# An eigenvalue sweep inside a reflector loop: two of its products move to ScalarE, its selection is rewritten, and its operations stand in another order

## The chip, the cores and the metric

One Trainium2 chip, a program on eight of its cores. The metric is the device time of the slowest core, in microseconds, as a median over runs of the whole program. Each core has a TensorE (PE), a VectorE (DVE), a ScalarE (ACT), a GpSimd (POOL) and a SyncE, each with its own list of instructions, and the lists wait for each other by semaphores.

## The reference

The input x is 128 batches of 120 nodes by 512 features; adj is one symmetric 120 x 120 matrix. Layer normalisation and a relu come first, then a block on the graph's Laplacian, whose eigenvectors U mix the nodes; the result is added to x.

```python
degv = A.sum(axis=0) + A.sum(axis=1) - jnp.diagonal(A)
Lap = jnp.diag(degv) - A
Ln = dinv[:, None] * Lap * dinv[None, :]
_, U = jnp.linalg.eigh(Ln)
agg = jnp.einsum('vn,bvd->bnd', U, features)
h = jax.nn.relu(agg @ W1 + b1)
...
return jnp.einsum('nv,bvd->bnd', U, z) + z
```

Between the two stands a small attention over the nodes (three pointwise convolutions, two max-pools, a softmax, a batch norm). The eigenvectors' signs must be those of the reference's solver, which is why the kernel follows that solver's own steps on a part of the matrix.

## The kernel before

Each core computes 16 of the 128 batches; the eigendecomposition is done by every core, whole. It comes first and runs for most of the time:

- a tridiagonalisation by 118 reflectors (STEPS), the loop `for k in range(STEPS)` in the VectorE block. A step's chain goes round PE (matrix times vector), ACT (a square root `sq`, two scaled copies RPS and RXS), POOL (the update of the matrix that is left, LQ) and DVE, which has some 20 small instructions a step: `sgh`, `av`, `SG`, `yv`, `v1`, `SB`, `rv`, `um`, `dm`, `nw`, `x_`, `q1`, `q2`, `k2`, `qg`. They work on vectors that lie over the partitions, one element each;
- beside them, from step 40 on (SWEEP_AT), the **leaf sweeps**: 48 sweeps (SWEEPS) of an implicit QL iteration in its rational form on a 15 x 15 leaf of another tridiagonal matrix. A sweep is some 28 operations on one partition, 1 x 1 or 1 x 15 numbers each. The table SCHEDULE gives each a slot: a step has 12 places (SLOTS) at which `leaf_part(k, i)` is called, and a sweep takes two steps, half 0 and half 1. So a sweep's operations stand in DVE's list between the reflector's own, wherever the table puts them, and the order in the list is the order in which they start;
- 39 sweeps are done so. The last 9 stand in `late_sweeps`, whose slots are taken one by one between the instructions of a bisection of all 120 eigenvalues over 128 partitions (four instructions a cycle, lines 559 to 573). It first yields LATE_FROM empty slots. `leaf_signs` follows it;
- the names in LATE are operations of the previous sweep that stand in half 0 of the next one.

The names of a sweep that this text needs: S the sum of the new weights, rS its reciprocal, A1 a dot product, dp = A1 rS the mean, Ln = L rS the normalised weights, c the distances from the mean, c2 their squares, cL = c Ln, e2 and t3 dot products, rE and dlt from them, then a root on ACT, den, rden, ns, the new eigenvalue guesses o, their squares o2 and reciprocals rc2. nf is a flag (1 where the shift is taken to lie at an entry), f its opposite; thr a threshold for the kept weights, Lk = Ln where L is below thr, X1 = c2 f, X2 = rc2 nf + X1, and the next sweep's S sums L = Lk X2. Lines: S, A1, e2, t3 are the helper dot2 (L930, two instructions, a custom one and the read of its accumulator), rS 963, Lmax 969, Ln 972, dp 975, c 978, cL 981, c2 984, den 1000, o 1011, o2 1014, rc2 1017, nf 1020, f 1023, thr 1026, X1 1029, Lk 1032, X2 1035. Those of the reflector step: sgh 1143, av 1150, SG 1155, yv 1159, v1 1164, SB 1165, rv 1168, um 1173, dm 1180, nw 1184. On ACT: the sign 1759, the root 1764, the entries 1769 to 1772, of which 1770 writes e2s = e2 / EPS^2 for the flags; QT 1813 is the last step of the transform from the reflectors. On POOL, 1980 and 1989 subtract the two products from LQ.

A DVE operation that needs an earlier one of DVE waits for a semaphore that the earlier one raises at its end (`vector_step` in the reflector chain, `leaf_step` in the sweeps).

Of the kernel before, what the change touches and what calls it, by code (L numbers as in the profile page):

```python
# [18 lines left out]
ACT = mybir.ActivationFunctionType  # L19
# [13 lines left out]
SLOTS = 12  # L33


SCHEDULE = (("Lk X2", "S", "rS", "A1", "Ln dp", "", "", "c", "cL c2", "Lmax e2", "t3 rE", "dlt"),
            ("", "", "", "", "den", "", "", "rden", "ns", "o", "nf f o2", "thr X1 rc2"))
LATE = ("Lk", "X2")
LATE_FROM = 52
SWEEPS = 48  # L40

TRIED_FIRST, TRIED, TRIED_LAST = 10, 16, 8
# [57 lines left out]
def gnn_block(nc, x, adj, W1, b1, W2, b2, g_w, g_b, th_w, th_b, ph_w, ph_b, wo_w, wo_b,  # L100
              bn_gamma, bn_beta, bn_mean, bn_var, consts, out):
    _, at = shape_constants()
    with ExitStack() as ctx:
# [265 lines left out]
        def column(v, n):  # L369
            return v.rearrange("(n o) -> n o", o=1)  # L370

        t3_done, turns = {}, []
        turned = bank[5][:, 128:256]

        @block.sync
# [52 lines left out]
        def _(dve):  # L428
# [363 lines left out]
            def twisted(ch, n, e, an, refine, al, ends_too):  # L792
# [127 lines left out]

            (S, Lmax, base, A1_, rS, dp, e2, t3, rE, d_l, dlt, sd, d_m, dd, root, den, rden, ns, lmin, e2s) = (
                lf[:, 400 + i:401 + i] for i in range(20))
            Ln, c_, cL, c2, o2, rc2, X1, X2, Lk, q1_, q2_, q3_ = (
                lf[:, 48 + 16 * i:48 + 16 * i + LEAF] for i in range(12))
            LAM, W, L0 = (lf[:, 16 * i:16 * i + LEAF] for i in range(3))

# [24 lines left out]
            def leaf_step(name, s):  # L953


                nf, f, thr = nF[:, s:s + 1], RW[:, 0, s:s + 1], RW[:, 1, s:s + 1]
                o, o_was, L = o_(s), o_(s - 1), L_(s)
                if name == "S" and s > 0:
                    after("X2")
                    did("S", dot2(L, S, Lk, X2, init=1e-37))  # L960
                elif name == "rS":
                    after("S")
                    did("rS", dve.reciprocal(rS, S))
                elif name == "A1":
                    after("S")
                    did("A1", dot2(q3_, A1_, o_was, L))
                elif name == "Lmax":
                    after("S")
                    did("Lmax", dve.tensor_reduce(Lmax, L, AX, ALU.max))
                elif name == "Ln":  # L970
                    after("rS")
                    did("Ln", TT(Ln, L, wide(rS), ALU.mult))
                elif name == "dp":
                    after("A1", "rS")
                    TT(dp, A1_, rS, ALU.mult).then_inc(s_dp, 1)
                elif name == "c":
                    dve.wait_ge(s_dp, s + 1)
                    did("c", TT(c_, o_was, wide(dp), ALU.subtract))
                elif name == "cL":
                    after("c", "Ln")  # L980
                    did("cL", TT(cL, c_, Ln, ALU.mult))
                elif name == "c2":
                    after("c")
                    did("c2", TT(c2, c_, c_, ALU.mult))
                elif name == "e2":
                    after("cL")
                    did("e2", dot2(q1_, e2, cL, c_, init=1e-30))
                elif name == "t3":
                    after("cL", "c2")
                    did("t3", dot2(q2_, t3, cL, c2))  # L990
                    t3_done[s] = lc.n
                elif name == "rE":
                    after("e2")
                    did("rE", dve.reciprocal(rE, e2))
                elif name == "dlt":
                    after("t3", "rE")
                    STT(out=dlt, in0=t3, scalar=0.5, in1=rE, op0=ALU.mult, op1=ALU.mult).then_inc(s_lw, 1)
                elif name == "den":
                    dve.wait_ge(s_lr, s + 1)
                    did("den", STT(out=den, in0=root, scalar=sd, in1=dlt, op0=ALU.mult, op1=ALU.add))  # L1000
                elif name == "rden":
                    after("den")
                    did("rden", dve.reciprocal(rden, den))
                elif name == "ns":
                    after("rden")
                    if 2 * s > STEPS - SWEEP_AT:
                        dve.wait_ge(s_lb, 2 * s)
                    STT(out=ns, in0=rden, scalar=e2, in1=dp, op0=ALU.mult, op1=ALU.subtract).then_inc(s_ns, 1)
                elif name == "o":
                    dve.wait_ge(s_ns, s + 1)  # L1010
                    did("o", TS(o, o_was, ns, 1e-8, ALU.add, ALU.add))
                elif name == "o2":
# [24 lines left out]
            def sweep_part(j):

# [227 lines left out]
            def leaf_signs():  # L1266
# [464 lines left out]
        def _(act):  # L1731
# [43 lines left out]
            for k in range(STEPS):  # L1775
# [680 lines left out]
```

## Time and profile before

| | |
|---|---|
| median of three runs | 704.22 us (703.80 to 704.25) |
| the profiled execution, its own time | 703.82 us |
| its span, from the first to the last instruction, slowest core (5) | 702.0 us |
| spans of the eight cores | 699.1 to 702.0 us |
| busy: DVE, PE, POOL, ACT | 631.7, 400.3, 280.4, 247.8 us |
| the reflector steps with sweeps in them | from about 137 to 377 us |
| the bisection with the last sweeps | to about 421 us |
| main stage on the batches (PE) | from about 552 us to the end |

A row of the timeline gives an instruction's start, its duration, its engine and line, the operation with what it writes and reads, and the shape; in square brackets stands how long the engine had been idle before it and who released it, where that was long. DVE's instructions overlap in such rows: the next can start before the one in front of it has ended, so durations on one engine don't add up to the time that passes. Idle time that is shorter than a few tenths of a microsecond is not listed, and shows only as a longer distance between two starts.

### The profile page before, as it was taken

How to read it: one execution, taken by the hardware profiler on the slowest of the kernel's cores; microseconds unless marked ns; L12 is line 12 of the kernel's file. 1: busy time of each engine (PE TensorE's matmuls, PEld its weight loads, DVE VectorE, ACT ScalarE, POOL GpSimd, SP SyncE). 2: the span in 40 equal slices, each digit the busy share in tenths (PEclk: the TensorE clock that was granted, in tenths of full speed). 3: DMA queues.
4: the chain of work that ended last, by engine and by line, in shares of the span. 5: the costliest groups of instructions: out<-in, count | busy, mean ns of one | idle time of the engine just before them, and what ended most of it. 6: DMA issues, size and time to landing. Idle time of an engine off the chain costs nothing.

```text
span 702.0 us, 13951 instructions; the slowest of 8 cores (699.1 to 702.0 us)
## 1 busy us (share of the span) xinstructions
PE 400.3 (57%) x2444; PEld 320.9 (46%) x2444; DVE 631.7 (90%) x4706; ACT 247.8 (35%) x965; POOL 280.4 (40%) x1166
## 2 busy tenths in 40 slices
PE   4999766766554443332235001576100599999995
PEld 3887655655443333221124000464000378777774
DVE  6778999999999999999987999999989688888883
ACT  1222112233333333333332212697100155455542
POOL 1655554666655555555520001233100044444441
PEclk9999999999999999999999999988555599999998
DMA  4000000000000000000000000122000011121221
GB/s 95 1 2 2 0 2 1 2 2 1 3 2 2 1 1 3 2 1 2 2 0 1 1 0 15 56 86 71 0 0 0 0 30 57 56 58 56 61 69 42
DMA packets 9404, 13.87 MB, mean 20 GB/s; under 512 B 2666, under 2 KB 3298, under 8 KB 9315
## 3 DMA queue, kind: packets, MB, share of 16 engines
q1 hardware_dynamic: 9315, 12.97, 6.7%
q14 instruction: 69, 0.57, 0.3%
q8 instruction: 20, 0.33, 0.2%
HBM read 9.03 MB, written 3.93 MB: 18 GB/s over the span
## 4 chain that ended last, share of the span: by engine, by line
DVE 65%; PE 26%; issue 7%; ACT 2%; POOL 1%; POOLq 0%; DVEq 0%; ACTq 0%
PE bank L2315 10%; DVE yv L1159 3%; DVE bank L1150 2%; DVE F L1192 2%; DVE Qs L568 2%; DVE Qs L573 2%; DVE bank L1143 2%; DVE rq L559 2%; DVE bank L1180 2%; PE bank L2380 2%; DVE rq L565 2%; DVE q L1197 2%; DVE qg L1211 2%; DVE lf L930 2%; PE bank L2146 2%
## 5 line engine op out<-in xcount | busy, mean ns | idle before, releaser
L2171 PE MATMUL bank<-F,yv 119*119 119x2 f32 (+58 forms) x236 | 42.8, 250 | 103.8 <-DVE yv L1159 102.4
L1778 ACT ACTIVATE sq<-bank 119x1 f32<-119x1 f32 (+58 forms) x118 | 19.5, 166 | 228.3 <-PE bank L2163 228.3
L2171 PEld LDWEIGHTS bank<-F,yv 119*119 119x119 f32 (+58 forms) x236 | 32.6, 192 | 125.0 <-DVE yv L1159 124.9
L2146 PE MATMUL bank<-C,F 118*118 118x118 f32 (+58 forms) x236 | 53.4, 322 | 40.2 <-DVE F L1187 39.7
L2070 POOL TENSOR_TENSOR prn<-pr,rsum 128x512 f32<-128x512 f32 x32 | 33.2, 1057 | 55.8 <-DVE rsum L1688 55.8
L2146 PEld LDWEIGHTS bank<-C,F 118*118 118x118 f32 (+58 forms) x236 | 32.2, 191 | 49.9 <-DVE F L1187 48.5
L2154 PE MATMUL bank<-C,F 118*118 118x118 f32 (+58 forms) x236 | 51.4, 314 | 0.0
L1977 POOL TENSOR_TENSOR colp<-LQ,RPS 118x1 f32<-118x1 f32 (+58 forms) x117 | 21.9, 187 | 71.7 <-ACT RPS L1740 71.6
L2084 POOL TENSOR_TENSOR outL<-outA,outH 121x512 fp32r<-121x512 f32 x16 | 20.6, 1290 | 71.9 <-DVE outH L440 71.9
L2167 PE MATMUL bank<-F,LQ 119*119 119x1 f32 (+58 forms) x236 | 40.5, 240 | 0.0
L2184 PE MATMUL bank<-C,cols 118*118 118x1 f32 (+58 forms) x234 | 40.3, 240 | 0.1
L1748 ACT ACTIVATE RXS<-bank,qg 118x118 f32<-118x118 f32 (+58 forms) x118 | 35.6, 302 | 12.5 <-DVE qg L1211 11.5
L1965 POOL TENSOR_TENSOR xsb<-SB,F 119x1 f32<-119x1 f32 (+58 forms) x118 | 21.9, 186 | 41.3 <-DVE SB L1165 37.8
L1920 ACT ACTIVATE pr<-bank,nmax 128x256 f32<-128x256 f32 x64 | 29.5, 475 | 24.4 <-DVE nmax L1681 24.4
L2163 PE MATMUL bank<-F 119*119 119x4 f32 (+58 forms) x236 | 36.3, 223 | 2.0 <-DVE F L481 1.0
L2167 PEld LDWEIGHTS bank<-F,LQ 119*119 119x119 f32 (+58 forms) x236 | 37.2, 212 | 0.0
L2154 PEld LDWEIGHTS bank<-C,F 118*118 118x118 f32 (+58 forms) x236 | 36.8, 210 | 0.0
L2163 PEld LDWEIGHTS bank<-F 119*119 119x119 f32 (+58 forms) x236 | 34.3, 197 | 5.3 <-DVE F L481 1.3
L1740 ACT ACTIVATE RPS<-bank,F 118x118 f32<-118x118 f32 (+58 forms) x118 | 36.2, 306 | 0.9 <-PE bank L2146 0.6
L1989 POOL TENSOR_TENSOR LQ<-LQ,RXS 117x117 f32<-117x117 f32 (+58 forms) x118 | 36.1, 306 | 0.7 <-ACT RXS L1748 0.7
L2184 PEld LDWEIGHTS bank<-C,cols 118*118 118x118 f32 (+58 forms) x234 | 35.9, 208 | 0.4
L1980 POOL TENSOR_TENSOR LQ<-LQ,RPS 117x117 f32<-117x117 f32 (+58 forms) x118 | 35.8, 303 | 0.0
(572 smaller groups left out, 1714.5 us busy)
## 6 DMA issues: line engine op xcount, KB each, us to landing
xin<-in_x_dram SPq DMA_DIRECT2D x16, 240.0 KB, 2.9
xres<-in_x_dram SPq DMA_DIRECT2D x16, 240.0 KB, 3.1
out_dram<-res SPq DMA_DIRECT2D x16, 240.0 KB, 2.7
w_sb<-in_L_gnn_W_dram SPq DMA_DIRECT2D x2, 256.0 KB
C<-consts_dram SPq DMA_DIRECT2D x1, 326.0 KB, 4.2
gwb<-in_L_gnn_g_w_dram SPq DMA_DIRECT2D x1, 60.0 KB
thb<-in_L_gnn_th_w_dram SPq DMA_DIRECT2D x1, 60.0 KB
phb<-in_L_gnn_ph_w_dram SPq DMA_DIRECT2D x1, 60.0 KB
```

The costliest lines, as they stand in the source:

```text
L1740: act.activation(RPS[0:n, k % 2, 0:n], bank[0][0:n, 0:n], ACT.Copy, scale=F[0:n, 3 * k + 3:3 * k + 4]).then_inc(s_rx, 1)
L1748: act.activation(RXS[0:n, k % 2, 0:n], RX[k % 2][0:n, 0:n], ACT.Copy, scale=qg[0:n, k:k + 1]).then_inc(s_rx, 1)
L1980: pool.tensor_tensor(A1[r, r], A1[r, r], RPS[r, par, r], ALU.subtract).then_inc(s_Aq, 1)
L1989: pool.tensor_tensor(A1[r, r], A1[r, r], RXS[r, par, r], ALU.subtract).then_inc(s_A, 1)
L2070: pool.tensor_tensor(prn[:, half_, :], pr[:, half_, :], rsum[:, par, half_].unsqueeze(2).broadcast_to([P, DC // 2, HALF]), ALU.mult).then_ ...
L2146: mm(bank[0][0:n, 0:n], spread(F[0:n, 3 * k + 4:3 * k + 5], n), ident[0:n, 0:n], start=True, stop=True).then_inc(s_row, 1)
L2154: mm(RX[k % 2][0:n, 0:n], spread(F[0:n, 3 * k + 3:3 * k + 4], n), ident[0:n, 0:n], start=True, stop=True).then_inc(s_xrow, 1)
L2163: mm(bank[3][0:m, 0:4], spread(x_k, m), F[0:m, 3 * k:3 * k + 4], start=True, stop=True).then_inc(s_dx, 1)
L2167: mm(bank[7][0:m, 0:1], LQ[0:m, 0:m], x_k, start=True, stop=True).then_inc(s_ax, 1)
L2171: mm(bank[4][0:m, k:k + 129:128], spread(yv[0:m, k:k + 1], m), F[0:m, 3 * k + 2:3 * k + 4], start=True, stop=True).then_inc(s_dy, 1)
L2184: mm(bank[5][0:m, k:k + 1], spread(cols[0:m, k:k + 1] if k >= 1 else LQ[0:m, m - 1:m], m), ident[0:m, m - 1:m], start=True, stop=True).the ...
L2315: l_ = mm(to, a[p], b[q], start=start and i == 0, stop=stop and i == 2)
```

## The change

Four things, all in the leaf sweeps:

1. The far flag f and the product X1 = c2 f are left out. In their place D = rc2 - c2 and X2 = D nf + c2, which gives the same selection for nf = 0 or 1. D stands in LATE, so it is done at the start of the next half 0. nf compares dd times EPS^2 with e2 in one instruction, so ACT no longer writes e2s. `leaf_signs`, which used the kept flags f, makes them all at once from the nf.
2. Ln and c2 are computed on ACT (`leaf_normal`, two ACTIVATEs in half 0 behind RXS: a scaled copy and a square with a bias); cL and t3 wait for them by a new semaphore, `leaf_normalised_and_squared`.
3. SCHEDULE has the operations in other slots: rS directly before A1 in one slot, slot 4 of half 0 empty, dp and Lmax in slot 5.
4. LATE_FROM goes from 52 to 76.

```diff
-SCHEDULE = (("Lk X2", "S", "rS", "A1", "Ln dp", "", "", "c", "cL c2", "Lmax e2", "t3 rE", "dlt"),
-            ("", "", "", "", "den", "", "", "rden", "ns", "o", "nf f o2", "thr X1 rc2"))
-LATE = ("Lk", "X2")
-LATE_FROM = 52
+SCHEDULE = (("D Lk", "X2", "S", "rS A1", "", "dp Lmax", "", "c", "cL", "e2", "t3 rE", "dlt"),
+            ("", "", "", "", "den", "", "", "rden", "ns", "o", "nf o2", "thr rc2"))
+LATE = ("D", "Lk", "X2")
+LATE_FROM = 76
...
-                elif name == "Ln":
-                    after("rS")
-                    did("Ln", TT(Ln, L, wide(rS), ALU.mult))
...
                 elif name == "cL":
-                    after("c", "Ln")
+                    after("c")
+                    dve.wait_ge(s_ln, 2 * s + 1)
                     did("cL", TT(cL, c_, Ln, ALU.mult))
-                elif name == "c2":
-                    after("c")
-                    did("c2", TT(c2, c_, c_, ALU.mult))
...
                 elif name == "t3":
-                    after("cL", "c2")
+                    after("cL")
+                    dve.wait_ge(s_ln, 2 * s + 2)
                     did("t3", dot2(q2_, t3, cL, c2))
...
-                    did("nf", TT(nf, dd, e2s, ALU.is_lt))
-                elif name == "f":
-                    dve.wait_ge(s_ld, s + 1)
-                    did("f", TT(f, dd, e2s, ALU.is_ge))
+                    did("nf", STT(out=nf, in0=dd, scalar=EPS ** 2, in1=e2, op0=ALU.mult, op1=ALU.is_lt))
...
-                elif name == "X1":
-                    after("f")
-                    did("X1", TT(X1, c2, wide(f), ALU.mult))
+                elif name == "D":
+                    after("rc2")
+                    did("D", TT(D_, rc2, c2, ALU.subtract))
...
-                    after("rc2", "X1", "nf")
-                    did("X2", STT(out=X2, in0=rc2, scalar=nf, in1=X1, op0=ALU.mult, op1=ALU.add))
+                    after("D", "nf")
+                    did("X2", STT(out=X2, in0=D_, scalar=nf, in1=c2, op0=ALU.mult, op1=ALU.add))
...
+                lc.mark(TS(fr, nF[:, :], -1.0, 1.0, ALU.mult, ALU.add))
...
+            def leaf_normal(s):
+
+                act.wait_ge(s_leaf, rS_done[s])
+                act.activation(lf[:, 48:48 + LEAF], REC[:, s + 1, 16:16 + LEAF], ACT.Copy, scale=rS).then_inc(s_ln, 1)
+                act.wait_ge(s_dp, s + 1)
+                act.activation(lf[:, 96:96 + LEAF], REC[:, s, 0:LEAF], ACT.Square, scale=-1.0,
+                               bias=dp).then_inc(s_ln, 1)
...
-                act.activation(e2s, e2, ACT.Copy, scale=EPS ** -2)
...
+                if 0 <= s < SWEEPS and half_ == 0:
+                    leaf_normal(s)
...
             for s in range((STEPS - SWEEP_AT) // 2, SWEEPS):
+                leaf_normal(s)
```

DVE at the border of two steps, from the end of half 1 to yv of the next half 0, before (in square brackets the semaphores that an instruction waits for; lines 1026, 1029, 1017, 1032, 1035 are thr, X1, rc2, Lk, X2; ISA is dot2, here S):

```order
L1026 TENSOR_SCALAR RW<-nF,lf 1x1 [waits leaf_step]
L1029 TENSOR_TENSOR lf<-lf,RW 1x15 [waits leaf_step]
L1017 RECIPROCAL lf<-lf 1x15 [waits leaf_step]
L1032 SCALAR_TENSOR_TENSOR lf<-REC,RW,lf 1x15 [waits leaf_step]
L1035 SCALAR_TENSOR_TENSOR lf<-lf,nF 1x15 [waits leaf_step]
L1143 TENSOR_SCALAR bank<-bank 29x1 [waits norm_ready]
L1150 SCALAR_TENSOR_TENSOR bank<-F,bank 29x1 [waits x_products,q_ready]
L1155 SCALAR_TENSOR_TENSOR SG<-sq,bank 29x1 [waits vector_step]
L930 ISA REC,lf<-lf 1x15 [waits leaf_step]
L930 ISA lf 1x1
L1159 SCALAR_TENSOR_TENSOR yv<-qg,bank 29x1 [waits vector_step]
```

and in the changed kernel (lines 1021, 1015, 1024, 1027, 1030 are thr, rc2, D, Lk, X2):

```order
L1021 TENSOR_SCALAR RW<-nF,lf 1x1 [waits leaf_step]
L1015 RECIPROCAL lf<-lf 1x15 [waits leaf_step]
L1024 TENSOR_TENSOR lf<-lf 1x15 [waits leaf_step]
L1027 SCALAR_TENSOR_TENSOR lf<-REC,RW,lf 1x15 [waits leaf_step]
L1138 TENSOR_SCALAR bank<-bank 27x1 [waits norm_ready]
L1145 SCALAR_TENSOR_TENSOR bank<-F,bank 27x1 [waits x_products,q_ready]
L1150 SCALAR_TENSOR_TENSOR SG<-sq,bank 27x1 [waits vector_step]
L1030 SCALAR_TENSOR_TENSOR lf<-lf,nF 1x15 [waits leaf_step]
L1154 SCALAR_TENSOR_TENSOR yv<-qg,bank 27x1 [waits vector_step]
```

X1 is gone, D stands directly behind rc2, X2 has moved behind SG into the place that S had, and S comes after yv.

DVE in the middle of half 0, from SB to nw, before (963 rS, 1168 rv, ISA is A1, 1173 um, 972 Ln, 975 dp, 1180 dm):

```order
L1165 RECIPROCAL SB<-SG 29x1
L963 RECIPROCAL lf<-lf 1x1 [waits leaf_step]
L1168 RECIPROCAL rv<-v 29x1 [waits vector_step]
L930 ISA lf<-REC 1x15 [waits leaf_step]
L930 ISA lf 1x1
L1173 TENSOR_TENSOR bank<-yv,SB 29x1 [waits y_ready,norm_reciprocal_ready]
L972 TENSOR_TENSOR lf<-REC,lf 1x15 [waits leaf_step,reciprocals_ready]
L975 TENSOR_TENSOR lf<-lf 1x1 [waits leaf_step]
L1180 TENSOR_TENSOR bank<-cols,bank 28x1 [waits vector_step,column_updated]
L1184 SCALAR_TENSOR_TENSOR nw<-SB,bank 29x1 [waits y_dots]
```

and now (ISA is S and then A1; 1163 rv, 964 rS, 1168 um, 1175 dm, 974 dp, 971 Lmax):

```order
L1160 RECIPROCAL SB<-SG 27x1
L931 ISA REC,lf<-lf 1x15 [waits leaf_step]
L931 ISA lf 1x1
L1163 RECIPROCAL rv<-v 27x1 [waits vector_step]
L964 RECIPROCAL lf<-lf 1x1 [waits leaf_step]
L931 ISA lf<-REC 1x15 [waits leaf_step]
L931 ISA lf 1x1
L1168 TENSOR_TENSOR bank<-yv,SB 27x1 [waits y_ready,norm_reciprocal_ready]
L1175 TENSOR_TENSOR bank<-cols,bank 26x1 [waits vector_step,column_updated,reciprocals_ready]
L974 TENSOR_TENSOR lf<-lf 1x1 [waits leaf_step]
L971 TENSOR_REDUCE lf<-REC 1x1 [waits leaf_step]
L1179 SCALAR_TENSOR_TENSOR nw<-SB,bank 27x1 [waits y_dots]
```

S has come in, rS stands behind rv, nothing stands between um and dm any more, and dp and Lmax stand between dm and nw.

ACT over one sweep, before (1740 RPS, 1759 the sign, 1748 RXS, 1764 the root, 1769 to 1772 the entries, 1778 the reflector's square root):

```order
L1740 ACTIVATE RPS<-bank,F 42x42 [waits update_rows,matrix_updated]
L1759 ACTIVATE lf<-lf,C 1x1 [waits leaf_step]
L1748 ACTIVATE RXS<-bank,qg 42x42 [waits update_x_rows,q_ready]
L1764 ACTIVATE lf<-lf 1x1 [waits leaf_square_ready]
L1769 ACTIVATE lf<-lf 1x1 [waits leaf_entry_ready]
L1770 ACTIVATE lf<-lf 1x1
L1772 ACTIVATE lf<-lf 1x1 [waits leaf_entry_before_last_ready]
L1778 ACTIVATE sq<-bank 41x1 [waits x_dots]
L1740 ACTIVATE RPS<-bank,F 41x41 [waits update_rows,matrix_updated]
```

and now (1738, 1765, 1746, 1770, 1775, 1777 and 1783 are the same; 1757 and 1759 are Ln and the square):

```order
L1738 ACTIVATE RPS<-bank,F 42x42 [waits update_rows,matrix_updated]
L1765 ACTIVATE lf<-lf,C 1x1 [waits leaf_step]
L1746 ACTIVATE RXS<-bank,qg 42x42 [waits update_x_rows,q_ready]
L1770 ACTIVATE lf<-lf 1x1 [waits leaf_square_ready]
L1775 ACTIVATE lf<-lf 1x1 [waits leaf_entry_ready]
L1777 ACTIVATE lf<-lf 1x1 [waits leaf_entry_before_last_ready]
L1783 ACTIVATE sq<-bank 41x1 [waits x_dots]
L1738 ACTIVATE RPS<-bank,F 41x41 [waits update_rows,matrix_updated]
L1746 ACTIVATE RXS<-bank,qg 41x41 [waits update_x_rows,q_ready]
L1757 ACTIVATE lf<-REC,lf 1x15 [waits leaf_step]
L1759 ACTIVATE lf<-REC,lf 1x15 [waits leaf_mean_ready]
```

The entries have one instruction less, and behind the RXS of half 0 two have come in, the first waiting for rS, the second for dp.

## Rows read from the trace of the kernel before

**Rows 1.** The page's chain that ended last, shares of the span by engine.

```profile
DVE 65%; PE 26%; issue 7%; ACT 2%; POOL 1%; POOLq 0%; DVEq 0%; ACTq 0%
```

**Rows 2.** Busy time (instructions) of each engine from 250 to 386 us, then clock and DMA.

```profile
250.00:386.00 136.00, 49.36 (x501) 35.42 (x500) 128.46 (x1306) 48.06 (x238) 60.88 (x347) 1.00 0.01 2
```

**Rows 3.** Timeline of VectorE, a step boundary: start, duration, engine, line, operation.

```profile
302.27 0.14 DVE L1023 TENSOR_TENSOR RW<-lf 1x1 f32<-1x1 f32 x1
...
302.55 0.20 DVE L1026 TENSOR_SCALAR RW<-nF,lf 1x1 f32<-1x1 f32 x1
302.67 0.15 DVE L1029 TENSOR_TENSOR lf<-lf,RW 1x15 f32<-1x15 f32 x1
302.75 0.23 DVE L1017 RECIPROCAL lf<-lf 1x15 f32<-1x15 f32 x1
302.92 0.13 DVE L1032 SCALAR_TENSOR_TENSOR lf<-REC,RW,lf 1x15 f32<-1x15 f32 x1
303.02 0.25 DVE L1035 SCALAR_TENSOR_TENSOR lf<-lf,nF 1x15 f32<-1x15 f32 x1
303.20 0.15 DVE L1143 TENSOR_SCALAR bank<-bank 21x1 f32<-21x1 f32 x1
...
303.46 0.15 DVE L930 CUSTOM_DVE_ANT_0 REC<-lf 1x15 f32<-1x15 f32 x1
...
303.55 0.20 DVE L1159 SCALAR_TENSOR_TENSOR yv<-qg,bank 21x1 f32<-21x1 f32 x1
```

**Rows 4.** The same timeline, the half 0 that follows.

```profile
303.94 0.14 DVE L930 CUSTOM_DVE_ANT_0 lf<-REC 1x15 f32<-1x15 f32 x1
...
304.02 0.15 DVE L1173 TENSOR_TENSOR bank<-yv,SB 21x1 f32<-21x1 f32 x1
304.10 0.16 DVE L972 TENSOR_TENSOR lf<-REC,lf 1x15 f32<-1x15 f32 x1
304.18 0.14 DVE L975 TENSOR_TENSOR lf<-lf 1x1 f32<-1x1 f32 x1
304.28 0.15 DVE L1180 TENSOR_TENSOR bank<-cols,bank 20x1 f32<-20x1 f32 x1
304.35 0.20 DVE L1184 SCALAR_TENSOR_TENSOR nw<-SB,bank 21x1 f32<-21x1 f32 x1
...
304.94 0.15 DVE L981 TENSOR_TENSOR lf<-lf 1x15 f32<-1x15 f32 x1
...
305.78 0.15 DVE L1143 TENSOR_SCALAR bank<-bank 20x1 f32<-20x1 f32 x1
```

**Rows 5.** Timeline of VectorE in a step without sweep instructions.

```profile
61.63 0.17 DVE L1173 TENSOR_TENSOR bank<-yv,SB 102x1 f32<-102x1 f32 x1
61.93 0.16 DVE L1180 TENSOR_TENSOR bank<-cols,bank 101x1 f32<-101x1 f32 x1
```

**Rows 6.** Timeline of ScalarE after that half 0.

```profile
305.17 0.16 ACT L1778 ACTIVATE sq<-bank 20x1 f32<-20x1 f32 x1 [2.24 <-PE bank L2163]
```

**Rows 7.** Timeline of VectorE, one X1.

```profile
214.71 0.28 DVE L1029 TENSOR_TENSOR lf<-lf,RW 1x15 f32<-1x15 f32 x1
```

**Rows 8.** Timeline of GpSimd at that moment.

```profile
214.68 0.28 POOL L1980 TENSOR_TENSOR LQ<-LQ,RPS 50x50 f32<-50x50 f32 x1
```

**Rows 9.** All X1 (L1029) from 208 to 256 us, durations in ns.

```profile
L1029 DVE TENSOR_TENSOR lf<-lf,RW x8: 152/259/290, 208.9 to 250.3; 1x15 f32<-1x15 f32 x8
```

**Rows 10.** Timeline of VectorE at the end of the reflector steps.

```profile
377.33 0.20 DVE L565 RECIPROCAL rq<-Qs 128x10 f32<-128x10 f32 x1
...
377.83 0.21 DVE L565 RECIPROCAL rq<-Qs 128x10 f32<-128x10 f32 x1
382.37 0.21 DVE L1000 SCALAR_TENSOR_TENSOR lf<-lf 1x1 f32<-1x1 f32 x1 [4.32 <-ACT lf L1764]
```

**Rows 11.** Timeline of ScalarE at the same place.

```profile
381.61 0.27 ACT L1813 ACTIVATE QT<-bank 120x120 f32<-120x120 f32 x1 [1.25 <-PE bank L2212]
381.77 0.28 ACT L1759 ACTIVATE lf<-lf,C 1x1 f32<-1x1 f32 x1
```

More of the change, by code:

```diff
@@ L300, in gnn_block @@
         s_lw = sem("leaf_square_ready")
+        s_ln = sem("leaf_normalised_and_squared")
         s_lr = sem("leaf_root_ready")
@@ L370, in column @@
             return v.rearrange("(n o) -> n o", o=1)
-        t3_done, turns = {}, []
+        rS_done, t3_done, turns = {}, {}, []
         turned = bank[5][:, 128:256]
@@ L919, in twisted @@
                 ch.wait()
-            (S, Lmax, base, A1_, rS, dp, e2, t3, rE, d_l, dlt, sd, d_m, dd, root, den, rden, ns, lmin, e2s) = (
-                lf[:, 400 + i:401 + i] for i in range(20))
-            Ln, c_, cL, c2, o2, rc2, X1, X2, Lk, q1_, q2_, q3_ = (
+            (S, Lmax, base, A1_, rS, dp, e2, t3, rE, d_l, dlt, sd, d_m, dd, root, den, rden, ns, lmin) = (
+                lf[:, 400 + i:401 + i] for i in range(19))
+            Ln, c_, cL, c2, o2, rc2, D_, X2, Lk, q1_, q2_, q3_ = (
                 lf[:, 48 + 16 * i:48 + 16 * i + LEAF] for i in range(12))
@@ L953, in leaf_step @@
             def leaf_step(name, s):
-                nf, f, thr = nF[:, s:s + 1], RW[:, 0, s:s + 1], RW[:, 1, s:s + 1]
+                nf, thr = nF[:, s:s + 1], RW[:, 1, s:s + 1]
                 o, o_was, L = o_(s), o_(s - 1), L_(s)
@@ L963, in leaf_step @@
                     did("rS", dve.reciprocal(rS, S))
+                    rS_done[s] = lc.n
                 elif name == "A1":
@@ L1289, in leaf_signs @@
                 fr, act_, aa = rows_[:, 0], rows_[:, 3], rows_[:, 2]
+                lc.mark(TS(fr, nF[:, :], -1.0, 1.0, ALU.mult, ALU.add))
+                yield
+                lc.wait()
                 lc.mark(dve.tensor_tensor_scan(RW[:, 4, 0:SWEEPS], fr, fr, 0.0, ALU.add, ALU.bypass))
@@ L1752, in scalar @@
                 return lf[:, 400 + i:401 + i]
-            dp, e2, t3, d_l, dlt, sd, d_m, dd, root, e2s = (scalar(i) for i in (5, 6, 7, 9, 10, 11, 12, 13, 14, 19))
+            rS, dp, e2, t3, d_l, dlt, sd, d_m, dd, root = (scalar(i) for i in (4, 5, 6, 7, 9, 10, 11, 12, 13, 14))
+            def leaf_normal(s):
[4 more added lines that the diff above has]
+                               bias=dp).then_inc(s_ln, 1)
             def leaf_sign(s):
```

## The prediction, made before the changed kernel had run

> **What bounds the kernel now.** I read the chain of waits first, then the windows by stage, then the timeline of VectorE (DVE) inside one sweep. The chain spends 65% of the span on DVE and 26% on TensorE [rows 1]. The sweeps run beside the reflector steps; in their later half DVE is busy 128.46 of 136.00 us, ScalarE (ACT) 48.06, GpSimd (POOL) 60.88 [rows 2]. So there a step lasts as long as DVE's own list, and ACT takes work free of charge if its results come in time. What an instruction costs on DVE is the distance from its start to the next start, not its duration: X1 (L1029) lasts 0.15 us, and rc2 starts 0.08 after it started [rows 3]. An instruction that needs its predecessor's result starts only after that has ended: X2 (L1035) at 303.02, rc2 ended at 302.75 + 0.23 = 302.98. The sum therefore goes by starts, and asks at each place whether the next instruction would have waited anyway.
>
> The own time of the profiled execution is 703.82 us: span 702.0 and 1.8 around it; the median is 704.22, so 0.40 above. I sum against 703.82. A difference under 0.2% (1.4 us) can't be told from none.
>
> **The loop, 39 sweeps, in three places.**
>
> *End of half 1 and start of half 0.* f is one issue slot: 302.27 to about 302.34, 0.07 us, gone. From thr (302.55) to yv (303.55) it is 1.00 us now [rows 3]. Afterwards: thr to rc2 0.13, the price of thr now; X1 (0.08) no longer lies between. rc2 to D: D reads rc2 and stands right behind it, so it starts 0.04 after rc2's end, 0.27 after its start; today Lk stands there and starts after 0.17. Then D 0.08. Lk costs 0.10 where it stands now (302.92 to 303.02), with part of its reading of thr perhaps under rc2's tail, and 0.18 if it pays in full as X2 does before sgh (303.02 to 303.20): its own row and X2's are equally near, so 0.14. sgh to S is 0.26; X2 comes into S's place, 0.15 by what thr and a 15-wide instruction cost (between 0.13 and 0.18), and S moves on. 0.13 + 0.27 + 0.08 + 0.14 + 0.26 + 0.15 = 1.03, so +0.03 (-0.03 to +0.10), and -0.07 for f.
>
> *Middle of half 0, yv to nw.* Now 303.55 to 304.35, 0.80 us [rows 3, 4]. Here lies the largest term. dm (L1180) needs um. um starts at 304.02 and ends at 304.17, dm starts at 304.28; Ln and dp stand between, and both lie inside that wait. In steps without a sweep, where nothing stands between, dm starts 0.30 after um (61.63, 61.93) although um ends after 0.17: 0.13 behind the end [rows 5]. So taking Ln away gives nothing back, and dp, which stood there free, now costs 0.07 behind dm, Lmax another 0.08 there. From yv, by the prices of rows 3 and 4: yv, v, SB, rS and rv 0.39 (303.55 to 303.94), A1 0.08 (303.94 to 304.02), S 0.09 (303.46 to 303.55), a wait of rS for S's read-out 0.04, um to dm 0.15 + 0.13 = 0.28, then dm, dp and Lmax to nw 0.23: 1.11, +0.31. rS's wait is not in the trace of before in this form: rv, 0.07, stands between and covers the read-out itself, but not the 0.04 that X2 waits behind rc2's end. It is 0.04 or 0, and I count 0.04.
>
> *nw to the end of half 0.* Now 304.35 to 305.78, 1.43 us [rows 4]. c2 goes and Lmax has moved forward: each 0.08 by X1's price. q2 and e2 come nearer to cL, whose end they then wait for: +0.04. -0.12.
>
> Sum of a sweep: +0.03 - 0.07 + 0.31 - 0.12 = **+0.15 us; times 39, +5.9**. With Lk at 0.10 and no wait of rS it is +0.07 (+2.7 in the loop), with Lk and X2 at 0.18 +0.22 (+8.6).
>
> **What ACT takes over.** Ln and the square run on ACT in half 0. There it idles 2.24 us before its next square root, and one small ACTIVATE lasts 0.16 to 0.28 [rows 6, 11]. cL starts 0.59 after nw (304.35, 304.94), so 1.70 after yv, and rS ends at about 0.6; t3, the first user of the square, starts three instructions after cL, over 0.3 later, and dp ends at about 1.1: some 0.9 us or more for one ACTIVATE in both cases. So 0; were this cover gone, ACT's next root would come later and DVE's sgh with it, one for one. e2s goes and saves ACT time that it doesn't lack: 0. nf by a two-operation instruction of one element: as now, 0.
>
> **The lock with POOL.** Where POOL subtracts its matrix (L1980), X1 lasts longer: 214.71 for 0.28, POOL's from 214.68 to 214.96 [rows 7, 8]. From 208 to 256 us it comes in 8 sweeps, with 259 ns as the median against 152 at least [rows 9]. With X1 gone 8 x 0.11 = **-0.9**. D, which adds a second operand from SBUF a little later, could be caught in the same way in the early sweeps, where POOL's rows are longer: 0 to 1.0, I take **+0.5**. The Trainium skill, "SBUF — State Buffer", in the reading of its port diagram, gives the reason: a DVE instruction with two SBUF inputs and a GpSimd one share a lock that the first to start keeps to its end. The stretched X1 agrees; by the rule alone the moved X2 may be caught too, which is the rival "lock" below.
>
> **The tail, 9 sweeps beside the bisection.** There 128-partition instructions stand in all gaps. f, X1, c2 and Ln go: 0.07 + 0.08 + 0.08 + 0.03, the last because much of it hides already; D adds 0.08 and a wait of about 0.03, Lk 0.06 of its possible 0.08, since less stands before it. About -0.08 a sweep (-0.18 to -0.04): **-0.7**.
>
> **The stall at the start of the tail.** den (L1000) waits 4.32 us for ACT's root, since ACT is bound to the reflectors' transform until QT (381.61 to 381.88) [rows 10, 11]. The first wait on ACT is now cL, eight of 24 positions earlier in the sweep, but LATE_FROM starts the sweep 24 positions later, that is six cycles of four instructions at 0.50 (377.33 to 377.83), 3.0 us. cL is then reached at about 379.7, released at 382.1 by Ln, which starts behind QT at 381.77 as ACT's next does today and lasts some 0.3: a stall of 2.4 instead of 4.32, **-1.9** (-1.0 to -2.5). What then comes late is the end of the sweeps, by a cycle of 24 positions against the bisection, whose later users don't wait for them.
>
> **The rest.** One more instruction for the kept flags: +0.1.
>
> 703.82 + 5.9 - 0.9 + 0.5 - 0.7 - 1.9 + 0.1 = **706.8 us**.
>
> **A rule that speaks against this.** In rows 3 and 4 independent instructions start 0.07 to 0.08 apart while lasting 0.14 to 0.16; only a dependent one waits. The Trainium skill, "VectorE: DVE Perf Modes", "The DRAIN you can't avoid", has it that the next instruction doesn't start before the pipe is empty, so that a semaphore costs nothing on top. By it the order would not matter, each instruction taken out would save its whole duration, about 0.15, and the loop would shrink by more than rival 1 has. The trace differs here: X1 and rc2 overlap.
>
> **Rivals.**
> 1. *Issue counts, waits don't* (not slower: faster). The waits of D on rc2 and of dm on um end with what they wait for on other engines, or are filled by the hardware, and the freed slots count in full: -0.07 - 0.08 - 0.08 - 0.08 + 0.08 = -0.23 a sweep, 39 times -9.0, 9 times -2.1; with the stall -1.9, the lock -0.9 and +0.1: 690.0 us. It decides where dm starts under 0.2 after um and D under 0.18 after rc2. For it: fewer instructions on an engine that is busy 94% of the stage. Against it: rows 3 and 5. Only one of the two waits absent (dm's): 0.21 less than my sweep, -0.06 each instead of +0.15: 706.8 - 39 x 0.21 = 698.6 us.
> 2. *Small waits don't come.* Lk hides its reading, rS doesn't wait: +0.07 a sweep, D not caught in the lock: 703.82 + 2.7 - 0.9 - 0.7 - 1.9 + 0.1 = 703.1 us, no difference.
> 3. *Lock.* X2, moved between SG and yv, or D meets POOL's matrix work in some 20 early sweeps at 0.11: +2.2, 709.0 us. For it: rows 7 and 9. Against: the POOL instruction is short in later sweeps and starts elsewhere.
>
> **Chances.** Forecast (705.2 to 708.7, a sweep at +0.11 to +0.20) 0.51; rival 3 0.10; rival 2 0.21; rival 1 0.10, its half 0.08. Slower by over 0.2% of 704.22 is above 705.6: most of the forecast and rival 3, 0.56; no difference is rival 2 and the low end of the forecast, 0.23; faster, below 702.8, is rival 1, its half and a little of rival 2, 0.21. The range that leaves out rival 1 and the far ends is 698.5 to 709.5.
>
> **What would show it.** In the steady timeline: dm 0.28 to 0.30 after um in half 0, with dp and Lmax behind it; D 0.27 after rc2; rS not directly after rv; two steps of a sweep 0.15 longer on DVE although it holds three instructions fewer; X1's stretches gone; one stall of about 2.4 us before cL in the tail. It is wrong if dm follows um within 0.2 us, if cL or t3 wait for ACT in the loop, or if the stall doesn't shrink.

## The result, and the profile after

The changed kernel takes 709.08 us (708.12 to 709.20, four runs), the kernel before 704.24 in the same rounds: 4.8 us more, a ratio of 1.0064 with an interval of 1.0051 to 1.0076. The forecast was 706.8, slower than before. The profiled execution took 709.2 us, 5.4 above the one of before; its span is 707.4 us on core 4.

The page's chain and the stage with the sweeps, as in [rows 1, 2]; DVE's share of the chain is 62% where it was 65, ACT's 3% where it was 2:

```profile
DVE 62%; PE 26%; issue 7%; ACT 3%; POOL 1%; DVEq 0%; POOLq 0%; ACTq 0%
```

```profile
250.00:386.00 136.00, 49.53 (x514) 35.72 (x514) 130.56 (x1242) 59.72 (x257) 62.55 (x356) 1.00 0.01 2
```

ACT's 48.06 us of [rows 2] have become 59.72, and DVE is not less busy for it (130.56 us where it was 128.46), though it executes 144 working instructions fewer over the whole program (4706 before, 4562 now).

VectorE's timeline at the border of two steps, to be laid beside [rows 3] (start, duration, engine, line; 1021 thr, 1015 rc2, 1024 D, 1027 Lk, 1138 sgh, 1030 X2, 1154 yv):

```profile
301.68 0.20 DVE L1021 TENSOR_SCALAR RW<-nF,lf 1x1 f32<-1x1 f32 x1
301.81 0.23 DVE L1015 RECIPROCAL lf<-lf 1x15 f32<-1x15 f32 x1
302.07 0.16 DVE L1024 TENSOR_TENSOR lf<-lf 1x15 f32<-1x15 f32 x1
302.16 0.24 DVE L1027 SCALAR_TENSOR_TENSOR lf<-REC,RW,lf 1x15 f32<-1x15 f32 x1
302.33 0.15 DVE L1138 TENSOR_SCALAR bank<-bank 23x1 f32<-23x1 f32 x1
...
302.60 0.22 DVE L1030 SCALAR_TENSOR_TENSOR lf<-lf,nF 1x15 f32<-1x15 f32 x1
302.74 0.20 DVE L1154 SCALAR_TENSOR_TENSOR yv<-qg,bank 23x1 f32<-23x1 f32 x1
```

From thr to yv it is 1.06 us, where it was 1.00 and 1.03 was forecast. D starts 0.26 after rc2, 0.03 after rc2's end; Lk, no longer in rc2's shadow, lasts 0.24 and keeps sgh off for 0.17 in this sweep.

The middle of the same half 0, beside [rows 4] (1168 um, 1175 dm, 974 dp, 971 Lmax, 1179 nw, 981 cL, 1201 k2, the last L931 is t3, 1138 sgh):

```profile
303.36 0.15 DVE L1168 TENSOR_TENSOR bank<-yv,SB 23x1 f32<-23x1 f32 x1
303.64 0.15 DVE L1175 TENSOR_TENSOR bank<-cols,bank 22x1 f32<-22x1 f32 x1
303.71 0.14 DVE L974 TENSOR_TENSOR lf<-lf 1x1 f32<-1x1 f32 x1
303.78 0.15 DVE L971 TENSOR_REDUCE lf<-REC 1x1 f32<-1x15 f32 x1
303.86 0.20 DVE L1179 SCALAR_TENSOR_TENSOR nw<-SB,bank 23x1 f32<-23x1 f32 x1
...
304.44 0.15 DVE L981 TENSOR_TENSOR lf<-lf 1x15 f32<-1x15 f32 x1
...
304.73 0.15 DVE L1201 SCALAR_TENSOR_TENSOR k<-q,gr 23x1 f32<-23x1 f32 x1
304.86 0.16 DVE L931 CUSTOM_DVE_ANT_0 lf<-lf 1x15 f32<-1x15 f32 x1
...
305.25 0.15 DVE L1138 TENSOR_SCALAR bank<-bank 22x1 f32<-22x1 f32 x1
```

dm starts 0.28 after um with nothing between; dp and Lmax follow it; yv to nw is 1.12 us, where it was 0.80. From nw to sgh it is 1.39, where it was 1.43 and 1.31 was forecast: t3 starts 0.13 after k2, although nothing that it needs is late. ScalarE's part of that half 0 (1757 Ln, 1759 the square, 1783 the next square root) shows it, beside [rows 6]:

```profile
303.38 0.30 ACT L1757 ACTIVATE lf<-REC,lf 1x15 f32<-1x15 f32 x1 [1.32 <-DVE lf L964]
303.89 0.31 ACT L1759 ACTIVATE lf<-REC,lf 1x15 f32<-1x15 f32 x1 [0.20 <-DVE lf L974]
304.68 0.16 ACT L1783 ACTIVATE sq<-bank 22x1 f32<-22x1 f32 x1 [0.48 <-PE bank L2171]
```

The square has ended at 304.20, before cL starts. ACT's idle time took both instructions in, and nobody waits for them in the loop.

At the end of the reflector steps, beside [rows 10, 11], first VectorE (981 cL), then ScalarE (1820 QT, 1757 Ln):

```profile
389.46 0.16 DVE L981 TENSOR_TENSOR lf<-lf 1x15 f32<-1x15 f32 x1 [2.43 <-ACT lf L1757]
```

```profile
388.90 0.27 ACT L1820 ACTIVATE QT<-bank 120x120 f32<-120x120 f32 x1 [1.25 <-PE bank L2220]
389.07 0.29 ACT L1757 ACTIVATE lf<-REC,lf 1x15 f32<-1x15 f32 x1
```

cL waits 2.43 us for Ln behind QT, where den had waited 4.32.

And all D (L1024) of the first 19 sweeps, as X1's in [rows 9], durations in ns:

```profile
L1024 DVE TENSOR_TENSOR lf<-lf x19: 161/172/291, 139.4 to 248.2; 1x15 f32<-1x15 f32 x19
```

Some of them last up to 291 ns as X1 did; the excess over the usual distance to the next start comes to 0.6 us in the first six sweeps.

### The profile page after: what moved, and what is told of

The parts are those of the page before. It is cut to its first block, busy times and chain, and to the rows that moved or that the text cites. A ratio compares the mean times of both kernels' runs of the same rounds, so it can differ in the third digit from the quotient of the medians.

```text
span 707.4 us, 13912 instructions; the slowest of 8 cores (705.3 to 707.4 us)
## 1 busy us (share of the span) xinstructions
PE 400.8 (57%) x2444; PEld 321.6 (45%) x2444; DVE 634.0 (90%) x4562; ACT 275.6 (39%) x1013; POOL 280.0 (40%) x1166
## 4 chain that ended last, share of the span: by engine, by line
DVE 62%; PE 26%; issue 7%; ACT 3%; POOL 1%; DVEq 0%; POOLq 0%; ACTq 0%
PE bank L2323 10%; DVE yv L1154 3%; DVE lf L931 3%; DVE bank L1145 2%; DVE Qs L574 2%; DVE bank L1175 2%; DVE rq L560 2%; DVE Qs L569 2%; DVE qg L1206 2%; DVE rq L566 2%; PE bank L2388 2%; DVE q L1192 2%; PE bank L2154 2%; ACT lf L1759 2%; DVE bank L1138 2%
## 5 line engine op out<-in xcount | busy, mean ns | idle before, releaser
L1757 ACT ACTIVATE lf<-REC,lf 1x15 f32<-1x15 f32 x48 | 14.7, 305 | 74.1 <-DVE lf L964 74.1
```

## Where the time went

The distance from one sweep's S to the next was taken apart over 37 sweeps, on core 5: for each pair of neighbouring instructions the median gap, and what single gaps have above it. The mean distance without that excess is called the steady sweep below. The largest part of what lies above it, and the one that differs most between the kernels, is one thing: VectorE stops for 0.1 to 0.4 us at every 128th entry of its list, counted in the trace, or is not seen to stop there. (An entry is a working instruction or a wait that stands as an instruction of its own.) One such place of the kernel before, the instruction that follows the last one of [rows 4] (L1143 at 305.78):

```profile
306.12 0.22 DVE L1150 SCALAR_TENSOR_TENSOR bank<-F,bank 20x1 f32<-20x1 f32 x1 [0.19 <-issue]
```

It starts 0.34 behind its forerunner, where it is 0.07 in the other sweeps; the profile puts the idle time down to "issue", that is to nothing it shows. Over the 37 sweeps:

| | median us | steady sweep us | stops, us in 37 sweeps | wait of the first tail sweep us |
|---|---|---|---|---|
| before | 704.24 | 5.646 | 4.6 | 4.3 |
| changed | 709.08 | 5.909 | 1.1 | 2.4 |
| e1 dp, Lmax between um and dm | 707.13 | 5.793 | 4.3 | 2.4 |
| e2 Lk ahead of D | 702.72 | 5.764 | 1.1 | 2.4 |
| e3 one wait for both of ACT | 708.92 | 5.843 | 4.3 | 2.6 |
| e4 changed, LATE_FROM 52 | 712.53 | 5.913 | 1.1 | 5.6 |
| e5 before, LATE_FROM 76 | 701.22 | 5.645 | 4.6 | 1.1 |
| e6 changed, nine memsets ahead | 712.31 | 5.907 | 5.3 | 2.4 |
| e7 e1 + e2 + e3, LATE_FROM 100 | 691.76 | 5.531 | 2.0 | none |
| e8 before, Ln and squares on ACT | 704.90 | 5.640 | 4.6 | 5.7 |
| e9 e7, Ln and squares on DVE | 699.14 | 5.624 | 4.3 | none |

So the change cost 39 x 0.26 = 10.3 us in the loop, and the stops gave 3.5 back. Nine tail sweeps became 0.09 us shorter each (5.08 to 4.99) and the wait at their start 1.9 us. Together that is 4.1 us more; the span of core 5 has 4.4 more.

## The experiments

**e1: dp and Lmax between um and dm.**

```diff
-SCHEDULE = (("D Lk", "X2", "S", "rS A1", "", "dp Lmax", "", "c", "cL", "e2", "t3 rE", "dlt"),
+SCHEDULE = (("D Lk", "X2", "S", "rS A1", "dp Lmax", "", "", "c", "cL", "e2", "t3 rE", "dlt"),
```

> The changed kernel with dp and Lmax moved from behind dm into the place between um and dm. Theory (the unfilled wait of dm for um costs time): both instructions lie inside the 0.28 us from um to dm and cost nothing there, yv to nw falls from 1.12 to about 0.96 us, 39 sweeps x 0.16 = 6.2 us, so about 703 us against 709.1 of the changed kernel; up to 3 us more if the short stops of VectorE every 128 instructions, of which the kernel before shows 4 us and the changed one 1 us, come back as its waits go: 703 to 706. Rival (the number of instructions counts, not their place): 709, nothing moves.

707.13 us, 2.0 less than the changed kernel, but above the 703 to 706 that the theory gave; ratio to before 1.0031 (1.0013 to 1.0048). Its timeline, one half 0 without a stop (1168 um, 974 dp, 971 Lmax, 1175 dm, 1179 nw):

```profile
313.52 0.15 DVE L1168 TENSOR_TENSOR bank<-yv,SB 19x1 f32<-19x1 f32 x1
313.69 0.15 DVE L974 TENSOR_TENSOR lf<-lf 1x1 f32<-1x1 f32 x1
313.77 0.15 DVE L971 TENSOR_REDUCE lf<-REC 1x1 f32<-1x15 f32 x1
313.85 0.14 DVE L1175 TENSOR_TENSOR bank<-cols,bank 18x1 f32<-18x1 f32 x1
313.91 0.20 DVE L1179 SCALAR_TENSOR_TENSOR nw<-SB,bank 19x1 f32<-19x1 f32 x1
```

um to nw is 0.39 instead of 0.50: the wait is filled, but not as well as expected, because dp starts only 0.17 after um. In e7 below Lmax stands in its place, with the same wait for rv's semaphore, and starts after 0.08; so it is most likely A1's result that dp waits for, whose read-out runs beside um. The steady sweep lost 0.12 us, 4.5 us in the loop, and the stops took 3.2 of it back. Another half 0 of the same kernel shows one of them:

```profile
301.72 0.15 DVE L974 TENSOR_TENSOR lf<-lf 1x1 f32<-1x1 f32 x1
302.11 0.16 DVE L971 TENSOR_REDUCE lf<-REC 1x1 f32<-1x15 f32 x1 [0.24 <-issue]
```

Lmax starts 0.39 behind dp instead of 0.08. The rival, that place doesn't matter, is out by the steady sweep, not by the time of the run alone.

**e2: Lk ahead of D.**

```diff
-SCHEDULE = (("D Lk", "X2", "S", "rS A1", "", "dp Lmax", "", "c", "cL", "e2", "t3 rE", "dlt"),
+SCHEDULE = (("Lk D", "X2", "S", "rS A1", "", "dp Lmax", "", "c", "cL", "e2", "t3 rE", "dlt"),
```

> The changed kernel with Lk ahead of D, so that D no longer stands directly behind rc2. Theory (D's wait for rc2 costs time, and Lk's reading of thr hides behind rc2): rc2, Lk, D to sgh takes 0.16 + 0.11 + 0.08 = 0.35 us instead of 0.52, 39 x 0.17 = 6.6 us, so about 702.5 us, up to 705.5 with the short stops back. Rival (D's 0.26 behind rc2 is the lock with GpSimd or the length of rc2 itself, wherever D stands): 708 to 709.

702.72 us; ratio 0.9971 (0.9954 to 0.9988): by this one exchange of neighbours the changed kernel is 6.4 us faster, and faster than before. VectorE (1015 rc2, 1027 Lk, 1024 D, 1138 sgh):

```profile
304.01 0.23 DVE L1015 RECIPROCAL lf<-lf 1x15 f32<-1x15 f32 x1
304.17 0.17 DVE L1027 SCALAR_TENSOR_TENSOR lf<-REC,RW,lf 1x15 f32<-1x15 f32 x1
304.28 0.16 DVE L1024 TENSOR_TENSOR lf<-lf 1x15 f32<-1x15 f32 x1
304.37 0.15 DVE L1138 TENSOR_SCALAR bank<-bank 21x1 f32<-21x1 f32 x1
```

rc2 to sgh is 0.36 instead of 0.52. Lk and its reading of thr lie in rc2's shadow and D finds rc2 done. The stops are the same as in the changed kernel to 0.1 us, since no instruction moved by more than one place and the lists are of one length. The steady sweep gives 5.7 us of the 6.4 (39 x 0.145); the rest lies in the tail, whose sweeps became 0.1 us shorter each, and in single gaps.

**e3: one wait for both results of ScalarE.**

```diff
                 elif name == "cL":
                     after("c")
-                    dve.wait_ge(s_ln, 2 * s + 1)
+                    dve.wait_ge(s_ln, 2 * s + 2)
...
                 elif name == "t3":
                     after("cL")
-                    dve.wait_ge(s_ln, 2 * s + 2)
```

> The changed kernel in which cL waits for both results of ScalarE and t3 for none. Theory (the second semaphore of t3 is an instruction of its own ahead of a custom one and costs 0.06 us, although the square has long been done): k2 to t3 falls from 0.13 to 0.07, 39 x 0.06 = 2.3 us, about 706.7 us. Rival (t3 really waits for the square): then cL waits for it instead and the time is 709 or more.

708.92 us, no less than the changed kernel. That looks like the rival, but the timeline has (1200 k2, L931 t3):

```profile
305.11 0.15 DVE L1200 SCALAR_TENSOR_TENSOR k<-q,gr 23x1 f32<-23x1 f32 x1
305.19 0.16 DVE L931 CUSTOM_DVE_ANT_0 lf<-lf 1x15 f32<-1x15 f32 x1
```

t3 follows k2 after 0.08, the steady sweep is 0.07 us shorter, 2.6 us in the loop: the theory's size. The stops rose by 3.2 us, since a sweep now has 72 entries in VectorE's list instead of 73 and the 128th falls elsewhere. A run's time alone would have led to the wrong verdict here.

**e4 and e5: LATE_FROM by itself.**

First the changed kernel (e4), then the kernel before (e5):

```diff
-LATE_FROM = 76
+LATE_FROM = 52
```

```diff
-LATE_FROM = 52
+LATE_FROM = 76
```

> The changed kernel with the old LATE_FROM of 52. Theory (the start of the tail is bound by ScalarE, which is busy until QT): cL of the first tail sweep is reached 24 positions, some 3 us, earlier, its wait grows from 2.4 to about 5.5 us, 712.1 us. Rival (the sweeps end earlier and what follows them gains as much): 709.

> The kernel before with LATE_FROM 76 instead of 52 and nothing else. Theory (the start of the tail is bound by ScalarE until QT): den of the first tail sweep is reached 24 positions, 3.1 us, later, its wait falls from 4.3 to about 1.2 us, 701.1 us. Rival (what comes behind the sweeps becomes late by the same 24 positions): 704.2, no difference.

712.53 us, ratio 1.0104 (1.0072 to 1.0136), and 701.22 us, ratio 0.9956 (0.9925 to 0.9987). VectorE's waits at the place, of e4 and of e5 (line waited at, who released it: us, times, longest):

```profile
DVE lf L981 <- ACT lf L1757: 5.6, 1, 5.6
```

```profile
DVE lf L1000 <- ACT lf L1764: 1.1, 1, 1.1
```

Both expectations hold to 0.5 us. 24 positions are worth 3.0 to 3.5 us while the wait has as much to give, and what follows the sweeps isn't late. This part of the change was a gain by itself: without it the change would have cost 8.3 us instead of 4.8.

**e6: nine memsets ahead of the loop.**

```diff
 begin, held = leaf_begin(), [(LEAF_AT, SLOTS // 2)]
+for i in range(502, 502 + 9):
+    dve.memset(lf[:, i:i + 1], 0.0)
```

> The changed kernel with nine memsets of one number in VectorE's list ahead of the reflector loop, where VectorE waits anyway; every later instruction of VectorE stands nine places further on. Theory (VectorE stops at every 128th instruction of its list, and where in a sweep that falls decides whether the stop is seen; the changed kernel is lucky with 1.4 us of it where other orders show 4.5 to 4.8): the steady sweep stays at 5.93 us, the stops add up to about 4.5 us, 712 us. Rival (those stops have another cause, or vary from run to run): 709.1 to 709.7.

712.31 us (712.12 to 712.69), 3.2 more than the changed kernel, with a steady sweep that is the same to 0.002 us and 4.2 us more of stops. So the stops go by an instruction's place in the list, and the changed kernel was lucky by about 3 us: a sweep of 73 entries meets every 128th at four places that creep by one position in 512 entries, and most of these lay where little or no stop shows. The kernel before, with 75, wanders over all places. What makes a place hide its stop these runs don't settle.

**e8: only the move to ScalarE.** The kernel before, with Ln and c2 taken out of VectorE's list and `leaf_normal` added on ACT as in the change, with the same waits of cL and t3.

```diff
-SCHEDULE = (("Lk X2", "S", "rS", "A1", "Ln dp", "", "", "c", "cL c2", "Lmax e2", "t3 rE", "dlt"),
+SCHEDULE = (("Lk X2", "S", "rS", "A1", "dp", "", "", "c", "cL", "Lmax e2", "t3 rE", "dlt"),
```

> The kernel before with Ln and the square on ScalarE as the change has them, and its other operations in their old slots with f and X1. Theory (Ln stood inside dm's wait and gives nothing; c2 gives 0.08 and the second semaphore of t3 takes 0.06): the steady sweep stays at 5.63 to 5.69 us; the first tail sweep waits for ScalarE at cL instead of den, eight positions earlier, some 1.2 us longer: 704 to 706, with the stops another 2 us either way. Rival (each instruction taken off VectorE gives its slot): 39 x 0.16 = 6.2 us less, about 699.

704.90 us, ratio 1.0009 (0.9999 to 1.0018). Two instructions a sweep are off VectorE and the steady sweep is the same, 5.640 to 5.646. Where Ln had been (1171 um, 974 dp, 1178 dm):

```profile
304.28 0.15 DVE L1171 TENSOR_TENSOR bank<-yv,SB 21x1 f32<-21x1 f32 x1
304.46 0.15 DVE L974 TENSOR_TENSOR lf<-lf 1x1 f32<-1x1 f32 x1
304.56 0.15 DVE L1178 TENSOR_TENSOR bank<-cols,bank 20x1 f32<-20x1 f32 x1
```

um to dm takes 0.28, where it took 0.26 with Ln in it [rows 4]: Ln was free, and taking it out made the place no shorter. The first tail sweep waits 5.7 us instead of 4.3.

That the steady sweep is the same is a balance, by the medians of the 37 sweeps: c2's place became 0.06 us shorter, um to dm 0.03 longer, and t3 to dlt 0.03 longer. The second semaphore of t3, for which the expectation counted 0.06, cost nothing here (1204 k2, L931 t3):

```profile
305.57 0.14 DVE L1204 SCALAR_TENSOR_TENSOR k<-q,gr 21x1 f32<-21x1 f32 x1
305.64 0.16 DVE L931 CUSTOM_DVE_ANT_0 lf<-lf 1x15 f32<-1x15 f32 x1
```

**e7 and e9: all waits filled, with and without ScalarE's help.** e7 is the changed kernel with e2 and e3, slot 4 as "Lmax dp", and LATE_FROM 100. e9 is e7 with Ln in slot 5, behind dm, and c2 behind cL, both on VectorE, and without `leaf_normal`. First the changed kernel to e7, then e7 to e9:

```diff
-SCHEDULE = (("D Lk", "X2", "S", "rS A1", "", "dp Lmax", "", "c", "cL", "e2", "t3 rE", "dlt"),
+SCHEDULE = (("Lk D", "X2", "S", "rS A1", "Lmax dp", "", "", "c", "cL", "e2", "t3 rE", "dlt"),
...
-LATE_FROM = 76
+LATE_FROM = 100
```

```diff
-SCHEDULE = (("Lk D", "X2", "S", "rS A1", "Lmax dp", "", "", "c", "cL", "e2", "t3 rE", "dlt"),
+SCHEDULE = (("Lk D", "X2", "S", "rS A1", "Lmax dp", "Ln", "", "c", "cL c2", "e2", "t3 rE", "dlt"),
```

> The changed kernel with Lk ahead of D, Lmax and dp between um and dm (Lmax first, since dp waits for the read-out of A1), one wait of cL for both results of ScalarE, and LATE_FROM 100. Theory (four separate waits on VectorE): a sweep loses 0.17 + 0.15 + 0.08 = 0.40 us, 39 x 0.40 = 15.6, and the wait of 2.4 us at the start of the tail goes: 691 us, up to 694.5 if the stops at every 128th instruction show again. Rival (the waits cover each other, or another engine becomes the bound): 698 or more.

> The order with the filled waits, Lk ahead of D, and LATE_FROM 100, but with Ln (behind dm) and the squares (behind cL) back on VectorE. Theory (what an instruction is worth depends on its place: moved to ScalarE from the order before it gave nothing, taken from a place with no wait it gives its slot): Ln 0.08 and c2 0.06 to 0.08 a sweep, 39 x 0.15 = 5.9 us, in the tail 9 x 0.16 = 1.4 us: about 699 us, 697 to 701 with the stops at every 128th instruction. Rival (VectorE's waits hide both here too): 692.

e7: 691.76 us (691.61 to 692.34), ratio 0.9825 (0.9808 to 0.9841). It computes all of the reference and is 12.5 us faster than the kernel before, 17.3 than the changed one. um to nw in it (1167 um, 971 Lmax, 974 dp, 1174 dm, 1178 nw):

```profile
304.21 0.15 DVE L1167 TENSOR_TENSOR bank<-yv,SB 19x1 f32<-19x1 f32 x1
304.29 0.15 DVE L971 TENSOR_REDUCE lf<-REC 1x1 f32<-1x15 f32 x1
304.36 0.14 DVE L974 TENSOR_TENSOR lf<-lf 1x1 f32<-1x1 f32 x1
304.47 0.15 DVE L1174 TENSOR_TENSOR bank<-cols,bank 18x1 f32<-18x1 f32 x1
304.54 0.20 DVE L1178 SCALAR_TENSOR_TENSOR nw<-SB,bank 19x1 f32<-19x1 f32 x1
```

0.33 us, where the changed kernel has 0.50. e9: 699.14 us, ratio 0.9932 (0.9915 to 0.9948). The same two instructions whose removal from the order before gave nothing in e8 are worth 7.4 us here, of which the steady sweep has 3.6 (39 x 0.093), the stops 2.3, and the rest lies in the tail and in single gaps. In the steady sweep it is Ln, which stands in no wait now (1179 dm, 974 Ln, 1183 nw):

```profile
304.59 0.15 DVE L1179 TENSOR_TENSOR bank<-cols,bank 20x1 f32<-20x1 f32 x1
304.67 0.16 DVE L974 TENSOR_TENSOR lf<-REC,lf 1x15 f32<-1x15 f32 x1
304.75 0.20 DVE L1183 SCALAR_TENSOR_TENSOR nw<-SB,bank 21x1 f32<-21x1 f32 x1
```

dm to nw is 0.16 with Ln between and 0.07 in e7. The slot of c2 is mostly made up for by shorter waits behind cL and at dlt.

## Why the prediction was right, and where its sizes were not

The forecast was slower, by waits on VectorE that the removed instructions had filled, and that is what happened. 709.08 lies 2.3 above 706.8: inside the whole range, but above the 705.2 to 708.7 of the forecast itself, as the sweep's +0.26 us lies above its +0.11 to +0.20. Term by term:

- **um to dm**: forecast 0.28 with dp and Lmax behind, yv to nw 1.11. Measured 0.28 and 1.12. e1 and e7 show that filling the place takes the time away, e8 that the Ln taken out of it was free.
- **D behind rc2**: forecast 0.27, measured 0.26. Lk was put at 0.14 between bounds of 0.10 and 0.18; it took 0.17 in the sweep shown and 0.15 in the median of the 37. thr to yv grew by 0.06 in the sweep shown and by 0.04 in the median, forecast 0.03. e2 shows the whole place to be worth 0.15 us a sweep.
- **nw to the end of half 0**: here a size was off. Forecast -0.12, measured -0.04 in the sweep shown and -0.02 in the median. c2 and Lmax gave the 0.16 counted for them, and q2 and e2 waited about 0.05 for cL where 0.04 was counted. The second semaphore on t3 was costed at nothing, since the square is done long before; but t3 starts 0.13 behind k2, where before it started 0.07 behind it. e3 shows it to be that wait: with one semaphore less it is gone. "nw to the end of half 0" is thus the term that was mis-sized, and with it the sweep came to +0.26 instead of +0.15, 4.3 us in the loop. e8 has the second semaphore on t3 too and doesn't pay for it; what decides between the two these runs don't settle.
- **Stops**: not in the forecast at all. They gave 3.5 us back, by luck of position, as e6 shows. The two misses nearly cancel, so the forecast is nearer than its sum deserves: with stops like those of before the changed kernel would have come near the 712.3 of e6.
- **ScalarE's part**: hidden, as forecast, but for a small thing: qg to dlt takes 0.14 us in the kernels with Ln and the square on ACT and 0.12 in before, e5 and e9 without them, 0.7 us in the loop. No run shows how that comes about.
- **The lock**: X1's stretches went (1.0 us over the 37 sweeps of before, 0.9 forecast; seven of the eight X1 in [rows 9] were stretched, not all eight), D's came (0.6 measured, 0.5 forecast). Each of the nine stretched D up to 190 us ends 0.02 to 0.03 us behind POOL's subtraction. That X2 would be caught in its new place did not come: its distance to yv is 0.14 to 0.15 in all 37 sweeps.
- **Tail**: -0.09 a sweep, forecast -0.08; the wait at its start 2.43, forecast 2.4. The 379.7 behind the 2.4 stands in the prediction without its working. den began to wait at 378.05 [rows 10]; eight positions of 0.125 us earlier and then 3.0 us later is 380.05, which would leave a wait of 2.0. So the close agreement is partly luck.
- **The end**: 1.0 of the 5.4 us between the profiled executions arises behind the bisection, where core 4 became the slowest; core 5 alone has 4.4 more (702.0 and 706.4).

Rival 1, that the freed slots count in full (690.0 us), fell with both its conditions: dm at 0.28, not under 0.2, and D at 0.26, not under 0.18. Its half fell with the first. Rival 2, no difference, had both small waits absent; both came. Rival 3 has almost the measured time, 709.0, but not by its mechanism: X2 was not caught, and D cost 0.6 us.

The Trainium skill, "VectorE: DVE Perf Modes", "The DRAIN you can't avoid", would have it that the next instruction starts only when the pipe is empty and a semaphore costs nothing extra; the same paragraph adds that an instruction that is not held starts earlier. The rows agree with the addition: independent instructions start 0.07 to 0.08 us apart while they last 0.14 to 0.16. So the section speaks less against the forecast than the prediction took it to. On the semaphore the rows differ in the changed kernel, where t3 started 0.06 us later with nothing to wait for, and agree in e8.

## What to carry to other kernels

On an engine that issues small instructions in a fixed order, price an instruction by the wait it stands in, not by its duration: taking one out of a wait gives nothing, and putting the wait's last filler elsewhere costs its slot there, while the wait stays. After any removal look again for what now stands between a producer and its user, and refill it: between the changed kernel and e7, which does the same work, 17 us lie in the order, one semaphore wait and the start of the tail, some 15 of them in the steady sweep. And compare steady periods, not only run times, when differences are under 1%: an accident of code position can hide or fake 3 us.

## What was not expected of the hardware

VectorE stops at every 128th entry of its list for up to 0.4 us, or shows no stop, depending on which place in the sweep the entry has; over the 37 sweeps that is between 1.1 us (changed) and 5.3 us (e6) for the same work. The pattern is the same on the cores looked at (0 and 4 or 5) and in all kernels with the same list up to there. That it is the fetching of instructions fits the page of the profile, whose instruction queue moved 68 packets of 0.56 MB in all, 8.2 KB each:

```profile
q14 instruction: 68, 0.56, 0.3%
```

In the traces of before, the changed kernel and e6, on cores 0 and 5, a packet of 8192 bytes of this queue, which serves other engines too, starts 0.3 to 1.0 us behind each of the 21 such places in the loop. That ties the places to the fetching; that the fetching causes the stop no run here proves. The Trainium skill, "Runtime: NRT & Kernel Launch", "Instruction fetch mechanics", has blocks of 16 KiB for 256 instructions whose crossing is mostly hidden. By its figures 8.2 KB are, as an estimate, 128 instructions, the distance seen here, and in this list, which keeps the engine busy, many of the stops are not hidden.

A wait on a second semaphore, long satisfied, cost 0.06 us ahead of a custom instruction in the changed kernel (e3 without it: k2 to t3 0.08 instead of 0.13), and nothing in e8, where the order around it is another one (k2 to t3 0.07).
